# Output projection and FFN matmul taken out of the window loop and run once per superblock, four windows per weight tile

## The edit

`window_post` now ends with the gated context, which it writes into `s_lt` (the tile that holds the transposed activations during projection and FFN, and is idle during the scan), at the window's own 1024 columns. A new function, called once after the four windows, streams each of the 16 tiles of Wo once and uses it for four matmuls, one for each window, into four PSUM banks. The results are staged in four tiles, and four layer norms with their residuals follow. The FFN is split in the same way: the layer norm, quantization and transposes of all four windows come first, then one pass over the 16 weight tiles with four matmuls each, then four layer norms. Weight loads fall from 64 to 16 for each of the two stages in a superblock; the matmuls are as many and as large as before.

```diff
@@ window_post
         VE(lambda e, gsl=gsl, wi=wi: e.scalar_tensor_tensor(
-            out=s_ctx[:].rearrange("p (h t) -> p h t", h=NP),
+            out=s_lt[:, wi * D:(wi + 1) * D].rearrange("p (h t) -> p h t", h=NP),
             in0=s_ys[:].rearrange("p (h t) -> p h t", h=NP),
             scalar=s_nwcol[:], in1=gsl, op0=ALU.mult, op1=ALU.mult),
-           ["ys", "nwcol", "gb"], ["ctx"])
+           ["ys", "nwcol", "gb"], ["lt"])
+
+    OUT_BANKS = [(p_pr, "ppr"), (p_kv, "pkv"), (p_ys, "pys"), (p_su, "psu")]
+    STAGING = [(s_ao, "ao2"), (s_scr, "scr"), (s_e1, "e1"), (s_e2, "e2")]
+
+    def out_ln_residual(wi):
+        stag, skey = STAGING[wi]
+        ln_stats(stag[:], skey)
+        VE(lambda e, stag=stag: e.tensor_scalar(
+            out=stag[:], in0=stag[:], scalar1=s_st[:, 0:1],
+            scalar2=s_st[:, 1:2], op0=ALU.add, op1=ALU.mult),
+           [skey, "st"], [skey])
+        xt = s_x[:, wi * D:(wi + 1) * D]
+        VE(lambda e, xt=xt, stag=stag: e.tensor_tensor(
+            xt, xt, stag[:], ALU.add), ["x", skey], ["x"])
+
+    def attn_out_batch(sb):
         for oh in range(2):
             for cc in range(8):
...
-                TE(lambda e, cc=cc, wsl=wsl: e.matmul(
-                    p_pr[:], s_ctx[:, cc * 128:(cc + 1) * 128], wsl,
-                    start=(cc == 0), stop=(cc == 7)),
...
-            VE(lambda e, oh=oh: e.tensor_tensor(
-                s_ao[:, oh * 512:(oh + 1) * 512], p_pr[:],
...
-        ln_stats(s_ao[:], "ao2")
...
+                for wi in range(4):
+                    bank, bkey = OUT_BANKS[wi]
+                    TE(lambda e, cc=cc, wsl=wsl, wi=wi, bank=bank: e.matmul(
+                        bank[:], s_lt[:, wi * D + cc * 128:wi * D + (cc + 1) * 128],
+                        wsl, start=(cc == 0), stop=(cc == 7)),
+                       [f"ws{par2}", "lt", bkey] if cc == 0
+                       else [f"ws{par2}", "lt"],
+                       [bkey + "w"] if cc == 7 else [])
+            for wi in range(4):
+                stag, skey = STAGING[wi]
+                bank, bkey = OUT_BANKS[wi]
+                VE(lambda e, oh=oh, stag=stag, bank=bank: e.tensor_tensor(
+                    stag[:, oh * 512:(oh + 1) * 512], bank[:],
+                    s_borep[:, oh * 512:(oh + 1) * 512], ALU.add),
+                   [bkey + "w", "borep"], [bkey, skey])
+        for wi in range(4):
+            out_ln_residual(wi)
@@ ffn_superblock
-            for oh in range(2):
-                for fb in range(8):
...
+        for oh in range(2):
+            for fb in range(8):
...
+                for wi in range(4):
+                    bank, bkey = OUT_BANKS[wi]
+                    TE(lambda e, fb=fb, wi=wi, wsl=wsl, bank=bank: e.matmul(
+                        bank[:],
                         s_lt[:, fb * SBT + wi * 128:fb * SBT + (wi + 1) * 128],
                         wsl, start=(fb == 0), stop=(fb == 7)),
...
+            for wi in range(4):
...
+        for wi in range(4):
+            out_ln_residual(wi)
@@ main loop, after the four windows of a superblock
             window_post(sb, wi)
...
+        attn_out_batch(sb)
```

More of the change, by code:

```diff
@@ L895, in window_post @@
         gsl = win_slice(s_gb, wi)
-        VE(lambda e, gsl=gsl: e.scalar_tensor_tensor(
-            out=s_ctx[:].rearrange("p (h t) -> p h t", h=NP),
+        VE(lambda e, gsl=gsl, wi=wi: e.scalar_tensor_tensor(
+            out=s_lt[:, wi * D:(wi + 1) * D].rearrange("p (h t) -> p h t", h=NP),
             in0=s_ys[:].rearrange("p (h t) -> p h t", h=NP),
             scalar=s_nwcol[:], in1=gsl, op0=ALU.mult, op1=ALU.mult),
-           ["ys", "nwcol", "gb"], ["ctx"])
+           ["ys", "nwcol", "gb"], ["lt"])
[12 more added lines that the diff above has]
+    def attn_out_batch(sb):
         for oh in range(2):
@@ L907, in window_post @@
                     [f"ws{par2}"], [f"ws{par2}"], tag="wostream")
-                TE(lambda e, cc=cc, wsl=wsl: e.matmul(
-                    p_pr[:], s_ctx[:, cc * 128:(cc + 1) * 128], wsl,
-                    start=(cc == 0), stop=(cc == 7)),
-                   [f"ws{par2}", "ctx", "ppr"] if cc == 0 else [f"ws{par2}", "ctx"],
-                   ["pprw"] if cc == 7 else [])
-            VE(lambda e, oh=oh: e.tensor_tensor(
-                s_ao[:, oh * 512:(oh + 1) * 512], p_pr[:],
-                s_borep[:, oh * 512:(oh + 1) * 512], ALU.add),
-               ["pprw", "borep"], ["ppr", "ao2"])
-        ln_stats(s_ao[:], "ao2")
[L918 to L924, removed]
+                for wi in range(4):
[15 more added lines that the diff above has]
+            out_ln_residual(wi)
     def ffn_superblock(sb):
@@ L952, in ffn_superblock @@
                        [bkey + "w"], [bkey, "lt"])
-            for oh in range(2):
-                for fb in range(8):
[L955 to L961, removed]
+        for oh in range(2):
+            for fb in range(8):
+                par2 = fb % 4
+                wsl = s_wrhs[:, par2 * 512:par2 * 512 + 512]
+                dma("sync" if par2 < 2 else "gpsimd", wsl,
+                    d_wtf[fb * 128:(fb + 1) * 128, oh * 512:(oh + 1) * 512],
+                    [f"ws{par2}"], [f"ws{par2}"], tag="wfstream")
+                for wi in range(4):
+                    bank, bkey = OUT_BANKS[wi]
+                    TE(lambda e, fb=fb, wi=wi, wsl=wsl, bank=bank: e.matmul(
+                        bank[:],
@@ L962, in ffn_superblock @@
                         s_lt[:, fb * SBT + wi * 128:fb * SBT + (wi + 1) * 128],
                         wsl, start=(fb == 0), stop=(fb == 7)),
[L964 to L967, removed]
-                    s_bfrep[:, oh * 512:(oh + 1) * 512], ALU.add),
-                   ["pprw", "bfrep"], ["ppr", "ao2"])
@@ L970, in ffn_superblock @@
[L970 to L977, removed]
+                       [f"ws{par2}", "lt", bkey] if fb == 0
+                       else [f"ws{par2}", "lt"],
@@ new lines, in ffn_superblock @@
+                       [bkey + "w"] if fb == 7 else [])
+            for wi in range(4):
+                stag, skey = STAGING[wi]
+                bank, bkey = OUT_BANKS[wi]
+                VE(lambda e, oh=oh, stag=stag, bank=bank: e.tensor_tensor(
+                    stag[:, oh * 512:(oh + 1) * 512], bank[:],
+                    s_bfrep[:, oh * 512:(oh + 1) * 512], ALU.add),
+                   [bkey + "w", "bfrep"], [bkey, skey])
+        for wi in range(4):
+            out_ln_residual(wi)
```

## The computation

```python
def step(S, inp):                       # H=16 heads, S is 64x64 per head
    k_t, q_t, v_t, beta_t, a_t = inp
    S = S * a_t[..., None, None]
    kv_mem = einsum('bhd,bhde->bhe', k_t, S)
    delta = (v_t - kv_mem) * beta_t
    S = S + k_t[..., :, None] * delta[..., None, :]
    y_t = einsum('bhd,bhde->bhe', q_t, S)
    return (S, y_t)
...
ctx = rmsnorm(ys, norm_w) * silu(gate)  # (b, l, 1024)
attn = ctx @ Wo.T + bo
...
# ffn: x and weight quantized in blocks of 32 to an FP6 grid, then
ffn = xd @ wd.T + bias
...
x = x + layernorm(attn(layernorm(x)))
x = x + layernorm(ffn(layernorm(x)))
```

## The kernel as it stood

| | |
|---|---|
| time, median of 3 runs | 7395.88 us (7390.75 to 7397.82) |
| profiled execution | 7393.26 us, span 7391.4 us on its slowest core |
| spans of the 8 cores | 7361.9 to 7391.4 us |
| TensorE matmul busy | 2815.4 us (38%) |
| VectorE busy | 2782.7 us (38%) |
| ScalarE busy | 1050.4 us (14%) |
| GpSimd busy | 781.3 us (11%) |
| chain that ended last, by engine | DVE 29%, DMA 26%, PE 21%, issue 13%, ACT 7% |
| mean granted TensorE clock | 0.574 of full speed on that core |

### One profiled run, no edit

How to read it: one execution, slowest core, us unless ns; L and a number is a source line. 1 busy time by engine, 2 the same in 40 slices (tenths; PEclk the granted TensorE clock), 3 DMA queues, 4 the chain that set the end, 5 groups by cost and what they waited for, 6 DMA issues and landing times.

```text
span 7391.4 us, 74715 instructions; the slowest of 8 cores (7361.9 to 7391.4 us)
## 1 busy us (share of the span) xinstructions
PE 2815.4 (38%) x22136; PEld 1582.9 (21%) x22136; DVE 2782.7 (38%) x6462; ACT 1050.4 (14%) x2243; POOL 781.3 (11%) x1240
## 2 busy tenths in 40 slices
PE   3205244443414244444423334444322515444332
PEld 1001032232301122322301112323210203223220
DVE  1340144443451134443442124444344114444344
ACT  1112111111111111111111111111111211111111
POOL 1100110111000111101000111111000011111000
PEclk9999555555557655555556755555555855555555
DMA  5312121222112122212112112212211212112211
GB/s 92 64 38 55 13 44 40 44 40 43 34 42 74 18 41 40 44 40 43 41 36 67 35 30 45 42 37 42 48 30 58 53 19 48 39 38 47 43 31 54
DMA packets 463820, 320.20 MB, mean 43 GB/s; under 512 B 241524, under 2 KB 444662, under 8 KB 463430
## 3 DMA queue, kind: packets, MB, share of 16 engines
q1 hardware_dynamic: 410438, 237.77, 14.3%
q0 software_dynamic: 52992, 77.66, 5.7%
HBM read 296.26 MB, written 27.44 MB: 44 GB/s over the span
## 4 chain that ended last, share of the span: by engine, by line
DVE 29%; DMA 26%; PE 21%; issue 13%; ACT 7%; DVEq 1%; POOL 1%; SPq 0%; ACTq 0%; POOLq 0%
DMA wrep<-wd 9%; DVE ptm L817 7%; DVE u L821 6%; DVE rr L564 3%; PE ppr L490 3%; PE ptr L826 2%; PE psu L839 2%; DMA wdst<-sc 2%; PE pys L852 2%; PE pys L780 2%; DMA wrhs<-wto 2%; DMA wrhs<-wtf 2%; PE ptr L788 2%; DMA prow<-pd 2%; DVEq L1106 1%
## 5 line engine op out<-in xcount | busy, mean ns | idle before, releaser
L826 PE MATMUL ptr<-idf,u 128*16 128x128 f32 x1024 | 258.8, 406 | 1400.9 <-DVE u L821 1273.5
L743 DVE TENSOR_TENSOR wrep<-wrep,bb 128x2048 f32<-128x2048 f32 x128 | 293.4, 2292 | 1024.4 <-DMA wrep<-wd 1024.4
L817 DVE TENSOR_TENSOR ptm<-wrep,u 128x120 f32<-128x120 f32 (+14 forms) x1920 | 513.3, 267 | 194.5 <-DVE u L821 8.5
L775 PE MATMUL pkv<-kc,s 64*64 64x16 f32 x4096 | 479.8, 265 | 132.0 <-DVE kc L751 132.0
L821 DVE TENSOR_TENSOR u<-u,ptm 128x120 f32<-128x120 f32 (+14 forms) x1920 | 447.9, 233 | 206.4 <-DVE ptm L817 8.9
L775 PEld LDWEIGHTS pkv<-kc,s 64*64 64x64 f32 x4096 | 454.4, 220 | 156.6 <-issue 152.5
L780 PE MATMUL pys<-qc,s 64*64 64x16 f32 x4096 | 460.7, 264 | 21.1 <-ACT ys L859 21.1
L780 PEld LDWEIGHTS pys<-qc,s 64*64 64x64 f32 x4096 | 450.7, 222 | 29.9 <-issue 29.9
L826 PEld LDWEIGHTS ptr<-idf,u 128*16 128x16 f32 x1024 | 99.4, 111 | 1548.1 <-issue 1507.9
L490 PE MATMUL ppr<-lt,wrhs 128*128 128x512 bf16 x1280 | 325.4, 400 | 217.2 <-DMA wrhs<-wtv 31.4
L845 DVE TENSOR_TENSOR s<-s,psu 128x512 f32<-128x512 f32 x128 | 88.0, 687 | 751.5 <-PE psu L839 751.5
(11 more groups left out here) (167 smaller groups left out, 4183.7 us busy)
## 6 DMA issues: line engine op xcount, KB each, us to landing
wrep<-wd SPq DMA_DIRECT2D x256, 512.0 KB, 5.1
wrhs<-wto SPq DMA_DIRECT2D x128, 128.0 KB, 2.2
wrhs<-wto POOLq DMA_DIRECT2D x128, 128.0 KB, 2.4
wrhs<-wtf SPq DMA_DIRECT2D x128, 128.0 KB, 2.2
wrhs<-wtf POOLq DMA_DIRECT2D x128, 128.0 KB, 2.4
sx<-x SPq DMA_DIRECT2D x4, 2048.0 KB, 8.0
ao<-pd SPq DMA_DIRECT2D x32, 256.0 KB, 4.6
out<-sx SPq DMA_DIRECT2D x4, 2048.0 KB, 6.6
```

The lines of the kernel that those rows point to most:

```text
L743: VE(lambda e, wv=wv, bb3=bb3: e.tensor_tensor(wv, wv, bb3, ALU.mult), [f"wrep{cp}", "bb"], [f"wrep{cp}"], tag="wrepscale")
L775: TE(lambda e, lhs=lhs, hp=hp, b0=b0, first=first: e.matmul(p_kv[b0:b0 + 64, hp * C:(hp + 1) * C], lhs, s_kc[b0:b0 + 64, hp * C:(hp + 1) * ...
L817: VE(lambda e, wsl=wsl, ub=ub, ptv=ptv: e.tensor_tensor(ptv, wsl, ub, ALU.mult), ["u", f"wrep{cp}"], ["ptm"], tag="slv_p")
L826: TE(lambda e, hp=hp, hpi=hpi: e.transpose(p_tr[0:16, hpi * 128:(hpi + 1) * 128], s_u[:, hp * C:(hp + 1) * C], s_idf[:]), ["u", "idf", "ptr"],
```

## Measured

Faster: a run takes 5.4% less time than it did.

| | before | after |
|---|---|---|
| time, median of 8 runs each | 7396.85 us (7388.57 to 7405.76) | 6998.59 us (6986.56 to 7006.02) |
| ratio to before | | 0.946, 95% interval 0.945 to 0.947 |
| span, slowest core of the profiled execution | 7391.4 us | 6988.3 us |
| HBM read | 296.26 MB | 245.93 MB |
| mean granted TensorE clock there | 0.574 | 0.587 |

The change takes 398 us off.

The account below looks back on a forecast made before the run. It took Wo and FFN as serial chain links, FFN matmuls mostly waiting for weight tiles. Gains of 82, 31 and 5 us less 31 us gave 87 per superblock, about 350 of 7395.9; predicted 7040 us, 8 in 10 between 6975 and 7105.

Parts of the forecast that it names:

- Waiting for tiles as the bound of the old stages: Old FFN window: matmuls need only 7 us of 14.0 us; the rest waits for weight tiles, each 2.2 us to land.
- Length of a batch: Each shared-tile batch of 64 matmuls: 27 us at half clock, taken as 23 us, plus 2 us of exposed evictions.
- the loads stay hidden: In both batches, a tile lasts 1.7 us over four matmuls and four buffers 6.8 us, which covers the loads.
- Layer norms: Behind the Wo batch: four layer norms take 30 us, less 3 us of overlap.
- Wo batch: At superblock end: 25 us plus the layer norms, against 21 us before, so 31 us lost per superblock.
- FFN: Per superblock: 4 x 14.0 us falls to 25 us, 31 us gained; some 5 us more from squares on ScalarE.
- Window boundaries: Between windows: three Wo stages vanish, 63 us, plus 14.8 us at the last; with 4 us of overlap, 82 us.
- The reason given for the last one: Last window boundary: prefix loads and subtraction, 14.8 us, waited for the Wo stage's staging tile; now inside the last chunk.
- The sum: Per superblock: boundaries, Wo batch, FFN and squares net 87 us; four times about 350 us, of 7395.9.
- The way to the other side: Both batches: buffers don't run ahead, 4.5 us a tile, 72 us a batch, 96 us lost per superblock, about 7430 us; slower 0.02.

Follow-up runs that it names:

- Wo alone: Changed kernel's `window_post` and Wo batch, with `ffn_superblock` from the kernel before: 7200.42 us, ratio 0.9707 to the kernel before.
- FFN alone: Changed kernel's `ffn_superblock`, with Wo left in the window loop as in the kernel before: 7246.2 us, ratio 0.9763 to the kernel before.

## Review

### Why the forecast was right, and which terms were off

**The main cause.** A weight tile is now used for four matmuls, and 48 of 64 loads of every batch are gone from the path. With the two stages deferred to the same place, but with every window streaming its own tiles, the kernel took 0.9887 of the time before against 0.946 with sharing: the sharing is worth 316 us, and deferral and overlap alone some 84. In that kernel a batch of 64 matmuls took 62 us, in the changed kernel 20.7 (Wo) and 18.8 us (FFN). With each tile shared by two windows a batch took 32.6 us in the mean and the kernel 103 us more than with four. When loads set the pace they come at 0.97 to 1.02 us a tile, with four buffers; four matmuls need 1.7 us at the half clock and 0.88 us at the full one. So four matmuls hide a load at the half clock, and at the full clock they nearly do (18.8 us for 16 tiles, 1.18 us each).

**Waiting for tiles as the bound of the old stages: right.** The forecast read from an old FFN window that 16 matmuls need 7 us of its 14.0 us. With shared tiles, 64 matmuls take less than 21 us where four such windows took 56.

**Length of a batch, forecast 25 us with evictions: too long.** The matmuls took 20.7 and 18.8 us; the forecast had 23 us for them and 2 us for the emptying of the PSUM banks. It took the rise of the granted clock from the projections, where it came some 12 us after the first matmul (the stretch with the mean of 0.81 begins 10.9 us behind it), and even so was generous: 12 us at 0.43 us a matmul and the rest at 0.22 make 20 us. In the Wo batch the step between matmuls fell from 0.43 to 0.22 us after 5.7 us, and in the FFN batch within 3.1 us. The forecast also said that the loads stay hidden. They did at the half clock. At the full clock the first matmul on four of the tiles of the Wo batch waited for its load, 2.3 us in all, and the emptying of the banks at the middle cost 1.6 us. At 0.43 us throughout, 64 matmuls would take 27.5 us; against 20.7 and 18.8 that is 15.5 us per superblock, an estimate of 62 us in all for what the full clock gives; no run holds the clock down with four windows per tile. The two levels are those that the Trainium skill names in "TensorE: Matmul & The Clock Gate", under "Wait — 56ns, not 53.3ns?": 426.7 ns from start to start at the low clock and 215.7 ns at the high one for 512 columns. The trace agrees (0.43 and 0.22 us).

**Layer norms, forecast 30 us less 3 us for four: too long.** They follow each other every 5.35 us and not every 7.5, which the four staging tiles allow: ScalarE squares the next window while VectorE still adds the residual of this one. The forecast had the overlap, and undersized it; the same holds for the four in the FFN. Together with the shorter batches this makes the Wo batch cost 22.7 us and not 31, and the FFN give 46.7 us and not 36, per superblock.

**Window boundaries, forecast 82 us for the three: right in size.** They gave 85.9 us. The reason given for the last one was incomplete, though. The forecast said that the prefix load of the next window waited for the tile in which Wo was staged. With that tile kept apart in the old kernel the boundary shrank by 12.8 us (10.8 in the mean of all cores and superblocks), and the load still couldn't move into the last chunk: it was issued at 1762.67, right behind eight Wo loads whose issues took the sync queue from 1717.35 on, as they waited for buffers. In the changed kernel, which has neither the shared tile nor Wo loads ahead in the queue, it was issued at 1673.71, and the boundary fell from 57.7 to 17.2 us. An old kernel with the queue freed and the tile still shared wasn't run. The kernel with the tile apart gained only 27 us as a whole: the last boundaries gave 43 us, and the two boundaries with norms grew by 2 us each, 16 us in all; why stays open.

**What the forecast missed: the scans grew by 8.8 us per superblock.** It had them unchanged, without a word on it. By the rule of this kernel's own plan, a DMA that reuses a semaphore slot also waits for the readers of the tiles that the slot's previous DMA touched. The change took 8 loads out of the sync queue between windows, and the tenth DMA behind the load of qkb became a half of a decay-matrix load in the scan, which then waited for chunk 0's last matmuls: VectorE stood idle for 6.27 us before the scaling in chunk 1, against 3.52 before. With that wait removed it stood idle for 4.09 us, and the kernel took 0.9407 of the time before in place of 0.946, 39 us less. In the mean of all cores the three scans together fell from 659.4 to 652.9 us, against 650.0 before the change, and on a chip that is 0.26% slower, which is 1.7 us of them: the wait explains nearly all of the growth, and 33 of the 39 us.

**The sum.** Forecast 87 us per superblock, found 101.1: boundaries +3.9, Wo batch +8.3, FFN +10.7, scans -8.8. Four times 87 us off 7396 is 7048 us, so the 7040 us that were forecast lie 8 us below their own sum. The time is 6998.6, within the range, and in part by luck: every term of the gain was put too small, and a loss that the forecast didn't have took some of it back. With the false wait gone the kernel takes 0.9407 of 7397, 6958 us, which is below the lower end of the range, 6975. The way to the other side that it named, a load and four matmuls in turn for each tile (72 us a batch), didn't happen; by the forecast's own figures it would have cost 94 us per superblock, not 96, for the two batches, and how 4.5 us come out of a load of 2.2 us and 1.7 us of matmuls it didn't say. The half-changes add up (by the ratios Wo alone saved 217 us, FFN alone 175 us, the whole 399), so no interaction of the two is needed.

### What to carry to other kernels

- When a stage waits for streamed weights, divide its length by its tiles and compare that with the matmul time per tile. Here a tile cost 0.97 to 1.02 us as long as loads set the pace, and two matmuls per tile at 0.22 to 0.43 us didn't hide it, while four nearly did.
- Taking a stage out of a loop also frees what stood behind it in a queue. Look which loads sat behind its loads in the same issuing queue; freeing the tile of the load behind them alone gave 12.8 us of a boundary that could give 40.5.
- After removing DMAs from a queue whose semaphores rotate, look again at what each slot now waits for: a false wait moved into the scan and cost 2 to 3 us per window.

### What the runs showed of the hardware

- The granted clock stayed at 0.50 through 62 us of dense but waiting matmuls: with one matmul per tile TensorE was busy for 32.95 of 61.8 us, at 0.50 throughout, and so it was in all 64 batches of the eight cores. With two per tile the mean of a batch was 0.69 to 0.91, 0.82 on average, with four 0.86 to 0.94, 0.9 on average. Sharing a tile thus pays twice: fewer waits, and then a faster clock. The Trainium skill says in "TensorE: Matmul & The Clock Gate", section "What's actually happening", that the throttled state is the default and activity releases it. The traces agree for the changed kernel, where in the first superblock the clock was 0.50 in the 9.5 and 10 us ahead of the two batches and rose to 1.00 inside them. With one matmul per tile TensorE was busy for half of each batch and the clock wasn't released.
- With two matmuls per tile the clock goes up and down within a batch. These are three stretches of the FFN batch of that kernel that follow each other (busy us and instructions of PE, PEld, DVE, ACT and POOL, then granted clock, DMA share and GB/s). At the half clock TensorE is busy for 6.11 of 6.8 and 5.17 of 6.9 us, and both times the clock rises behind the stretch; at the full clock between them the same matmuls take less time, TensorE is busy for 3.75 of 6.8 us, and the clock falls again:

```profile
2123.80:2130.60 6.80, 6.11 (x14) 1.53 (x14) 1.29 (x2) 0.00 (x0) 1.61 (x3) 0.50 0.29 96
2130.60:2137.40 6.80, 3.75 (x16) 1.25 (x15) 1.29 (x2) 1.15 (x2) 1.62 (x3) 1.00 0.47 140
2137.40:2144.30 6.90, 5.17 (x13) 1.18 (x11) 1.29 (x2) 0.00 (x0) 1.61 (x3) 0.51 0.37 110
```

- The clock doesn't rise at a fixed time after the first matmul. In the changed kernel's first superblock it took 5.7 us in the Wo batch and at most 3.1 us in the FFN batch, though TensorE had been busy for 3.75 of the 9.5 us ahead of the first and for 1.98 of the 10 us ahead of the second. That is no property of the stage: over all cores and superblocks it took 2.7 to 6.1 us in either batch. The stretches ahead of, at the start of and inside that FFN batch (columns as before):

```profile
2090.90:2100.90 10.00, 1.98 (x8) 0.83 (x9) 6.58 (x10) 1.06 (x4) 0.00 (x0) 0.50 0.01 2
2100.90:2104.00 3.10, 3.07 (x8) 1.11 (x9) 0.00 (x0) 0.00 (x0) 0.00 (x0) 0.55 0.02 4
2104.00:2108.00 4.00, 3.63 (x17) 1.47 (x15) 0.00 (x0) 0.00 (x0) 1.07 (x2) 1.00 0.42 118
```

  What sets the moment stays open.
- A stream that moves 132 GB/s for one core (DMA share 0.44) with four 128 KB tiles in flight was bound by the turnaround of its buffers: with one matmul per tile, the waits of the chain for a load were 2.57 and 2.66 us, each with about 0.5 us of issue ahead of it. The remedy in the Trainium skill, "DMA: Bandwidth & Descriptors", section "Rules for kernel authors", is to issue a DMA early and wait for it late. The old stages did so for their first four tiles only: at the last window boundary the sync queue issued the first Wo load at 1716.38 and the first Wo matmul ran at 1753.61.
